# Row-sum reciprocals, a GpSimd scaling and VectorE's row statistics change their places in an attention and expert kernel

## The edit

On VectorE, the reciprocals of steps 2 and 6 move ahead of the evacuation of k and the scalings of q and k; in step 7 they stay behind. The row statistics of the token rows move from the end of step 4 to step 3 ahead of the maximum, and those of the next input rows from the end of step 3 to step 4 ahead of the maximum (batch 0 keeps the old place for the latter, and the last entry for the former). On GpSimd, the fourth scaling moves from steps 2 and 6 (ahead of their `qk_lo`) to steps 1 and 5. There they stand behind the `qk_lo` of that step; the third scaling keeps its place ahead of it. No instruction is added or removed.

```diff
--- before.py
+++ after.py
@@ -1066,15 +1066,15 @@
                         refine(b, 4)
                     if hp == 5 and nxt and not entry:
                         scale(b, 4, 2)
-                    if hp == 2 and cur:
-                        scale(b, 0, 3)
-                    if hp == 6 and nxt and not entry:
-                        scale(b, 4, 3)
                     if (cur and nxt) or (cur and hp < UNITS - 1) or (nxt and hp == UNITS - 1):
 
                         need(hi_ready, u + 2)
                         need(scored, u)
                         nc.gpsimd.tensor_tensor(qk_lo[par][:, :], qkT[par][:, :], qk_hi[par][:, :].bitcast(F32), ALU.subtract).then_inc(lo_ready, 1)
+                    if hp == 1 and cur:
+                        scale(b, 0, 3)
+                    if hp == 5 and nxt and not entry:
+                        scale(b, 4, 3)
                     if hp == 5 and cur and not nxt:
                         refine(b, 4)
 
@@ -1419,7 +1419,7 @@
                         need(attended, u - 2)
                         half = 512 if last_entry else 1024
                         nc.vector.tensor_copy(probT[:, 0:half], mx[:, 0:half]).then_inc(probT_ready, 1)
-                    rows_first = (hp == 2 and prv) or (hp in (6, 7) and nxt)
+                    rows_first = hp == 7 and nxt
                     tail = cur and not nxt
                     if not rows_first:
                         inverses(b, hp, cur, prv)
@@ -1452,6 +1452,13 @@
                         need(tok_out, (b - 1) * 16)
                         need(xh2_ready, b - 1)
                         nc.vector.tensor_tensor(flat_rows(tok), flat_rows(xr_sb), ch[slot_bank(b, (2, 0))][:, :], ALU.add).then_inc(dve_read, 1)
+                    if hp == 3 and prv and not last_entry:
+
+                        need(dve_read, through("dve", b, (2, 0)))
+                        row_stats(tok, 2)
+                    if hp == 4 and has_second(b) and prv:
+                        need(x_in, (b + 3) * 16)
+                        row_stats(x_sb, 0)
                     if hp == 7 and cur and nxt:
                         first_projection(b)
                     if hp == 7 and prv and nxt:
@@ -1481,16 +1488,13 @@
                         nc.vector.tensor_tensor(o_lo[:, pair, :], av[:, 0:N], o_hi[:, pair, :].bitcast(F32), ALU.subtract).then_inc(o_split, 1)
                     if hp in (0, 3, 4, 7) and (cur if hp < 2 else nxt):
                         head_sums(b, hp, 0)
-                    if hp == 3 and has_second(b):
+                    if hp == 3 and has_second(b) and not prv:
                         need(x_in, (b + 3) * 16)
                         row_stats(x_sb, 0)
-                    if hp == 4 and prv:
+                    if hp == 4 and last_entry:
 
                         need(dve_read, through("dve", b, (2, 0)))
-                        if last_entry:
-                            last_stats()
-                        else:
-                            row_stats(tok, 2)
+                        last_stats()
                     if last_entry and hp == 6:
                         routing_constants(chain)
                     if hp == 6 and prv:
```

## What the kernel has to compute

```python
shift = silu(t) @ W_ada.T + b_ada
h = ln(x, ln1_g, ln1_b) + shift
qkv = (h @ Wqkv.T).reshape(b, n, 3, H, HD)
q = ln(qkv[:, :, 0].transpose(0, 2, 1, 3), qn_g, qn_b)
k = ln(qkv[:, :, 1].transpose(0, 2, 1, 3), kn_g, kn_b)
v = qkv[:, :, 2].transpose(0, 2, 1, 3)
attn = softmax(einsum('bhnd,bhmd->bhnm', q, k) / sqrt(HD))
o = einsum('bhnm,bhmd->bhnd', attn, v).transpose(0, 2, 1, 3).reshape(b, n, H * HD)
x = x + o @ Wout.T
tok = x.reshape(-1, d)
gate = softmax(tok @ Wgate.T)
vals, idx = top_k(gate.T, 512)              # each expert takes its 512 best tokens
g = ln(tok[idx], mlp_g, mlp_b)
y = gelu(g @ fc1s[e].T + b1s[e]) @ fc2s[e].T + b2s[e]
tok = tok.at[idx].add(y * vals)
```

## Where the time went without the edit

| what | value |
|---|---|
| median of 3 runs | 1151.21 us (1150.68 to 1155.15) |
| the profiled execution's own time | 1149.96 us |
| its span | 1148.2 us |
| TensorE matmul busy | 1091.6 us (95%) |
| VectorE busy | 878.9 us (77%) |
| ScalarE busy | 728.7 us (63%) |
| GpSimd busy | 626.7 us (55%) |
| granted TensorE clock, mean | 0.993 of full |
| GpSimd idle between its `qk_lo` of step 1 and the scaling of the probabilities in step 2 | 1.68 us |
| VectorE's two scalings in step 2 (line 965, at 415.32 us) | 1.28 us together |
| one pair of row statistics (from 432.80 to 433.83 us) | 1.03 us |
| VectorE idle ahead of the maximum in steps 3 and 4 | 1.17 and 0.98 us |
| TensorE, last matmul of a chunk to the attention product, start to start, in steps 1 and 3 | 0.32 and 0.33 us |
| the same in steps 4 and 5 | 0.55 and 0.54 us |

### One profiled run, no edit

The page is one execution under the profiler, slowest core; times in us unless marked ns, Lnnn a source line. Parts: engine busy times, 40 slices in busy tenths (PEclk is TensorE's granted clock), DMA queues, the critical chain, the costliest instruction groups (busy, mean ns, idle before and its releaser), DMA issues.

```text
span 1148.2 us, 24631 instructions
## 1 busy us (share of the span) xinstructions
PE 1091.6 (95%) x8046; PEld 859.5 (75%) x8052; DVE 878.9 (77%) x1693; ACT 728.7 (63%) x1991; POOL 626.7 (55%) x656
## 2 busy tenths in 40 slices
PE   8899999999999999999999999999988779999996
PEld 6677778777777777777878777777765248889985
DVE  6888787878777877878787887777776867777773
ACT  5767777777777776777777777777773214555441
POOL 2666666666656566566666665666572033553332
PEclk9999999999999999999999999999999999999998
DMA  5000000000001000000000000000003304554422
GB/s 183 19 11 20 19 20 19 18 18 18 18 18 37 18 18 18 18 18 18 18 18 18 18 18 25 29 9 20 11 19 111 108 25 143 159 133 115 110 29 28
DMA packets 31775, 48.62 MB, mean 42 GB/s; under 512 B 7920, under 2 KB 28528, under 8 KB 30448
## 3 DMA queue, kind: packets, MB, share of 16 engines
q1 hardware_dynamic: 25584, 39.49, 10.6%
q0 software_dynamic: 6144, 8.52, 4.0%
HBM read 35.29 MB, written 12.71 MB: 42 GB/s over the span
## 4 chain that ended last, share of the span: by engine, by line
PE 33%; issue 28%; POOL 26%; DVE 7%; ACT 3%; POOLq 1%; DMA 1%; SPq 0%; DVEq 0%; ACTq 0%
POOL prob L1060 11%; POOL qk_lo L1077 10%; PE ch L508 5%; PE ch L510 5%; PE ch L509 5%; POOL qn L965 3%; PE av L1691 2%; PE sc L1592 2%; PE pq L1645 1%; PE mx L1636 1%; PE sc L508 1%; PE sc L510 1%; PE sc L509 1%; DVE hit L845 1%; DVE probT L1421 1%
## 5 line engine op out<-in xcount | busy, mean ns | idle before, releaser
L1060 POOL TENSOR_TENSOR prob<-prob,inverse 128x512 f32<-128x512 f32 x254 | 260.8, 1048 | 247.8 <-DVE inverse L1400 247.8
L1171 ACT ACTIVATE prob<-sc,m 128x256 f32<-128x256 f32 x512 | 235.8, 475 | 116.7 <-DVE m L1472 113.6
L1472 DVE TENSOR_REDUCE m<-sc 128x4 f32<-128x1024 f32 x127 | 155.4, 1224 | 80.3 <-PE sc L1592 80.1
L1421 DVE COPY probT<-mx 128x1024 f32<-128x1024 f32 (+1 forms) x128 | 155.4, 1214 | 57.2 <-PE mx L1636 56.2
L1077 POOL TENSOR_TENSOR qk_lo<-qkT,qk_hi 128x512 fp32r<-128x512 f32 x128 | 171.8, 1342 | 19.1 <-ACT qk_hi L1153 19.0
L508 PE MATMUL ch<-w_hi,hT_lo 128*128 128x512 f32 x384 | 169.7, 442 | 2.6 <-DVE hT_lo L1333 2.2
L509 PE MATMUL ch<-w_lo,hT_hi 128*128 128x512 f32 x384 | 151.6, 395 | 0.0
L510 PE MATMUL ch<-w_hi,hT_hi 128*128 128x512 f32 x384 | 151.4, 394 | 0.0
L1691 PE MATMUL av<-probT,V 128*64 128x256 f32 x1024 | 138.8, 392 | 6.8 <-DVE probT L1421 2.9
L1636 PE MATMUL mx<-con,prob 128*128 128x128 f32 x1024 | 134.1, 273 | 2.7 <-POOL prob L1060 2.7
L1636 PEld LDWEIGHTS mx<-con,prob 128*128 128x128 f32 x1024 | 117.4, 140 | 16.7 <-POOL prob L1060 3.1
(11 more groups left out here) (222 smaller groups left out, 2656.3 us busy)
## 6 DMA issues: line engine op xcount, KB each, us to landing
fcw<-experts SPq DMA_DIRECT2D x8, 2048.0 KB
x_sb<-x SPq DMA_DIRECT2D x16, 256.0 KB, 2.7
xr_sb<-x SPq DMA_DIRECT2D x16, 256.0 KB, 2.7
out<-tok SPq DMA_DIRECT2D x16, 256.0 KB, 2.2
rows_dram<-xh SPq DMA_DIRECT2D x16, 256.0 KB, 2.2
prob<-w_qk SPq DMA_DIRECT2D x2, 512.0 KB, 6.7
qn<-w_qk SPq DMA_DIRECT2D x2, 512.0 KB, 7.0
V<-w_vT SPq DMA_DIRECT2D x2, 512.0 KB, 6.8
```

Source lines behind the costliest of these rows:

```text
L1060: nc.gpsimd.tensor_tensor(pr, pr, r, ALU.mult).then_inc(normalised, 1)
L1171: ins = nc.scalar.activation(prob[hp % 2][:, g * N:(g + 1) * N], sc[:, g * N:(g + 1) * N], ACT.Exp, bias=m[hp % 2][:, g:g + 1], scale=-1.0 ...
L1421: nc.vector.tensor_copy(probT[:, 0:half], mx[:, 0:half]).then_inc(probT_ready, 1)
L1472: nc.vector.tensor_reduce(m[hp % 2][:, :], sc[:, :].rearrange("p (g n) -> p g n", n=N), AX.X, ALU.min).then_inc(max_ready, 1)
```

## On the chip

The kernel now needs 0.56% more time.

The changed kernel takes 1157.36 us (median of 8 runs, 1155.91 to 1162.35) against 1151.18 us before (median of 8): ratio 1.0056, 95% interval 1.0044 to 1.0069. It is slower by 6 us, where 1142 us, 9 us faster, was forecast. The profiled execution's span went from 1148.2 to 1154.5 us.

The account below looks back on a forecast made before the run. TensorE, busy 95% of the span, was taken as the bound. Gains of 0.4 + 0.22 + 0.15 = 0.77 us per batch, times 14, gave 1140.4 us; less 1.6 us of that gain, 1142 us, 8 in 10 between 1136 and 1150.

Parts of the forecast that it names:

- Step 3: Transposes into pq stop waiting 0.6 us for GpSimd's fourth scaling; low part of hT shrinks about 0.4 us; net gain 0.4.
- The price set for the two engines meeting: 1.6 us taken off the total gain for newly meeting GpSimd and VectorE work: scalings, steps 2 and 6; token statistics, step 3.
- the strongest way to the other side: Stretched statistics and scalings delay maxima, hT_lo and probT copies; a batch loses 0.1 us: 1152.6 us; chance of slower 0.06.
- Steps 4 and 5: Row statistics no longer ahead of the probT copy, so attention products start sooner: gains of 0.22 and 0.15 us a batch.
- Step 6: Earlier fourth scaling and reciprocals give nothing: attention product, scores and transposes never waited for that scaling; scores not late.
- fourteen like batches: About fourteen loop batches have all the moved parts; 0.77 us saved per batch, times 14, is 10.8 us.

## Afterwards

### Why the prediction was wrong

**The main cause.** The reciprocals of the row sums now stand ahead of VectorE's two scalings of q and k in step 2. They release GpSimd's scaling of the probabilities sooner, so that GpSimd works beside these two scalings, and the two engines hold each other up. The two scalings grow from 1.28 to 2.77 us, so the maximum of the scores behind them starts 0.97 us later relative to TensorE's work, and the high and low part of hT (the split input of the next projection), which VectorE makes behind the maximum, are late too: the projection of step 3 waits 1.24 us in every batch (18.2 us in all, before 2.2). Three measured kernels isolate it. With the row statistics moved alone the kernel took 1146.8 us; with the reciprocals first as well, and nothing else, 1158.96 us. And with the changed kernel's order kept, but GpSimd's work beside these scalings cut to a sixteenth of its columns, the scalings took 1.37 us, the wait was gone and the kernel took 1128.95 us (one run).

**What the two engines do to each other.** VectorE's scaling of a 128x512 tile, with both inputs and its output in on-chip memory, takes 0.64 us in a pair with GpSimd idle (the low part of hT 0.69), and up to 1.5 us with GpSimd busy; the rows count the time it is held up as busy time of the instruction, not as idle time in front of it. It goes in turns, instruction by instruction. GpSimd's fourth scaling ran until 420.48 us, VectorE's first scaling until 421.02, GpSimd's next until 421.94, VectorE's second until 422.47, GpSimd's last until 423.37: each ended 0.5 us (VectorE) or 0.9 us (GpSimd) behind the one before it on the other engine, a little less than the 0.64 and 1.04 us it takes by itself. With one GpSimd scaling of 1.05 us started before them, in the kernel with the reciprocals put back, VectorE's pair took 1.92 us, with a row of three it took 2.77. GpSimd pays too, 2.93 instead of 2.04 us for its pair. Not every instruction of VectorE is held up. The maximum, which reads the scores from the accumulator memory, took 1.21 us beside GpSimd and 1.22 without, and the row statistics 1.04 us beside GpSimd and 1.03 without. The Trainium skill, in "SBUF — State Buffer", section "Who interferes with whom", says that a VectorE instruction with two inputs in that memory contends with a GpSimd instruction that reads it, that the pair of ports which the two share is an exclusive lock, and that on this chip a tensor_reduce never contends. The trace agrees on all three: 1.28 against 2.77 us for the scalings; the ends of the instructions above, which take turns whole; and, besides the maximum, a tensor_reduce that reads on-chip memory (the sum of squares, at 429.08 us of the kernel before), which took 0.67 us with GpSimd's scaling running beside it from 428.81 to 429.85.

**Step 3, forecast as a gain of 0.4 us a batch: this is the step that failed.** The forecast was that the transposes of q and k no longer wait 0.6 us for GpSimd's fourth scaling, that the low part of hT then decides when the projection starts, and that, 0.4 us shorter, it lets the projection start 0.4 us sooner. That the wait goes was right. That the low part of hT then decides, and gets shorter, was right too: it fell from 1.42 to 0.69 us. But hT's low part stands at the end of a chain on VectorE, the scalings, the maximum, the high part, the low part, and the prediction shortened its last link and left the first at 1.28 us. Set side by side by the attention product of step 2 (415.02 before, 419.40 after, 4.38 later), the maximum starts 0.97 us later, the high part adds 0.45 (1.35 us for 0.90, as it now meets GpSimd's `qk_lo`), the low part takes off 0.72, and the projection starts at 420.69 before and 425.76 after, 5.07 later. Step 3 lost 0.69 us where 0.4 was to be won.

**The price set for the two engines meeting: 1.6 us in all, a tenth of a microsecond a batch.** The prediction had seen the effect, since it put hT's 1.42 us down to GpSimd, and did not apply that ratio to the 1.28 us. Had it done so, the two scalings would have come out near 2.8 us, and the maximum about 1.1 us late; set against the 0.6 us to be won, the sign of step 3 would have been open. The 1.7 us in which it took GpSimd for idle (415.10 to 416.77) are the very stretch in which VectorE's two scalings run (415.32 to 416.60). It named lateness by such meetings as the strongest way to the other side, at 1152.6 us; the measured 1157.36 lies above even that. That way was right for the scalings, but not for the row statistics, which were to stretch from 1.0 to about 1.7 us and stayed at 1.04.

**Steps 4 and 5, forecast as gains of 0.22 and 0.15 us by the row statistics' new places: right.** From the projection of step 3 to the attention product of step 4 it is 8.01 us before and 7.79 after, and from product to product 6.44 and 6.24 us: 0.22 and 0.20. With the statistics moved alone the period fell by 0.41 us and the kernel by 4.5 us.

**Step 6, forecast as nothing: right in the loop.** VectorE's scalings grew there too, from 1.28 to 3.0 us, but no projection from hT stands behind them, and TensorE goes from the product of step 6 to the transposes of step 7 in 4.36 us before and after.

**The fourth scaling without the reciprocals** is worth nothing: with it and the statistics moved the kernel took 1146.93 us, with the statistics alone 1146.8 us. The wait for it turned into one of 0.56 us for the scaled probabilities.

**The sum.** Per batch +0.69 - 0.22 - 0.20 = +0.27 us; the traces show a period 0.31 us longer. Batches 1 to 14 make 4.2 us of it. At the last attention product the changed kernel was 7.8 us behind (881.78 for 873.98). Of the rest, 2.65 us arose in batch 0, where VectorE's scalings of step 6 took 2.61 us, a cast behind them 1.12 for 0.26, and the attention product of step 7 waits 2.31 us for `probT` instead of 0.49. Another 0.94 us arose in the last batch, where one set of scores waits 2.49 us instead of 1.01. These 3.6 us stood nowhere in the prediction, which counted fourteen like batches. Behind the attention phase another 1.05 us went by, in a stretch (885 to 894 us) with a mean granted TensorE clock of 0.80, against 1.00 before, and 2.55 us were made up again in the expert phase, around the gathers; why was not looked into. The kernel with only the statistics moved shows 0.80 there too, so that this clock is not the changed kernel's own.

### What to carry to other kernels

Before an instruction is released earlier, look at what the other engine of the pair VectorE and GpSimd does at the new time: a small releasing instruction (here a reciprocal of 0.17 us) moves a long one (2 us on GpSimd) beside work that until then had the memory to itself. Price such a meeting at the longest duration that the same kind of instruction shows anywhere in the trace, for every instruction of the chain that meets it, and compare the sum with the idle time in front of the next wait that TensorE depends on. An idle stretch of GpSimd beside critical VectorE work isn't free time.

### What was not expected of the hardware

The size of the meeting and its evenness: GpSimd and VectorE alternated, so that two VectorE instructions of 0.64 us became 2.77 us in step 2 and 3.0 us in step 6 in every loop batch. The high part of hT, a cast with one input, took 0.41 us where it fell between two of GpSimd's scalings (in the kernel with the reciprocals put back; the second of these grew from 1.04 to 1.26 us), 0.59 to 0.90 us in other kernels, and 1.35 us behind GpSimd's `qk_lo`: what this cast and the instructions with two inputs in on-chip memory cost here depends on GpSimd's place at that moment as much as on their size.
